# A decoder layer on eight cores: cross attention by pairs of heads, key copies moved on Pool, and new orders in the tail

## The diff under test

TensorE's loop does units 6 to 11 in three periods of a pair each: two units of scores, two units of transposes, then both halves of one group's outputs. VectorE and ScalarE follow with orders to match. Pool makes both halves of the odd key copy behind the rotation, and clears `q_z` behind the group norm's roots. In the tail the turned x of each tile goes to two banks with a count for each, and the last hidden products of the second tile are split around the first transposes of the hidden rows.

```diff
--- before.py
+++ after.py
@@ -261,6 +261,7 @@
         H_BANK = ((2, 3, 4, 5), (0, 1, 6, 7))
         HT_BANK = ((2, 3, 4, 2), (0, 1, 6, 0))
         FY_BANK = (5, 7)
+        XT_BANK = ((0, 6), (0, 7))
         HR_ON = (("dve", "pool", "pool", "dve"), ("dve", "act", "pool", "dve"))
         HQ_ON = (("dve", "dve", "act", "act"), ("dve", "act", "dve", "act"))
         R_BANK, Z_BANK = (7, 0), (7, 1)
@@ -530,13 +531,11 @@
 
             def odd_keys(rows, n):
                 pool.wait_ge(k_lo_done, 2 * KC)
-                pool.wait_ge(qk_cos_done, 2 * n + 2)
+                pool.wait_ge(qk_cos_done, 4)
                 pool.tensor_copy(k_o[rows, :, :], raw(k_e[DK:2 * DK, :, :])).then_inc(k_turn, 1)
                 pool.wait_ge(k_turn, n + 1)
 
             for u in range(4):
-                if u == 2:
-                    odd_keys(slice(0, DK), 0)
                 pool.wait_ge(tab_in[u // 2], 16)
                 pool.wait_ge(qk_raw_done, u + 1)
                 if u >= 2:
@@ -544,9 +543,9 @@
                 table = tab[:, 2 * (u // 2), 2 * (u % 2):2 * (u % 2) + 2, :].rearrange("p c t -> p (c t)")
                 pool.tensor_tensor(qk_cos[:, u % 2, :], qk_raw[:, u % 2, :], table, ALU.mult).then_inc(qk_cos_done, 1)
             pool.wait_ge(qk_rot, 4)
-            pool.memset(raw(q_z[:, :, :, :]), 0.0)
             w_split_lo(13)
             pool.wait_ge(w_lo_pool, 1)
+            odd_keys(slice(0, DK), 0)
             odd_keys(slice(DK, 2 * DK), 1)
             pool.tensor_copy(k_e[DK:2 * DK, :, :], raw(k_e[0:DK, :, :])).then_inc(k_dup, 1)
             pool.wait_ge(k_dup, 1)
@@ -558,6 +557,7 @@
                 pool.wait_ge(root_in, g + 2)
                 pool.tensor_tensor(gn_rs[:, g], gn_ve[:, g], mhalf[:TT, 0:8].rearrange("p (t h) -> p t h", t=2), ALU.pow).then_inc(gn_rstd, 1)
 
+            pool.memset(raw(q_z[:, :, :, :]), 0.0)
             for t in range(NT):
                 pool.wait_ge(b_var, t + 1)
                 pool.sem_inc(held_pool, 1)
@@ -757,17 +757,17 @@
             y_copy(0)
             bv_copy(NST - 2)
             in_order((y_copy, 1), (f, 13), (q_split, 0), (f, 14), (exp, 0), (exp, 1), (q_split, 1), (f, 15), (exp, 2), (bv_copy, NST - 1),
-                     (exp, 3), (exp, 4), (f_sign, 0), (pt_copy, 3), (exp, 5), (o_copy, 0), (exp, 6), (f_sign, 1),
-                     (pt_copy, 5), (exp, 7), (o_copy, 1), (exp, 8), (f_sign, 2), (pt_copy, 7), (exp, 9), (o_copy, 2), (f_sign, 3), (exp, 10), (f_sign, 4),
-                     (pt_copy, 9), (exp, 11), (o_copy, 3), (exp, 12), (pt_copy, 11), (r_copy, 0), (exp, 13), (f_sign, 5),
+                     (exp, 3), (exp, 4), (f_sign, 0), (pt_copy, 3), (exp, 5), (o_copy, 0),
+                     (exp, 6), (exp, 7), (pt_copy, 5), (f_sign, 1), (o_copy, 1), (exp, 8), (exp, 9), (pt_copy, 7), (f_sign, 2), (o_copy, 2),
+                     (exp, 10), (exp, 11), (pt_copy, 9), (f_sign, 3), (o_copy, 3), (exp, 12), (f_sign, 4), (pt_copy, 11), (r_copy, 0), (exp, 13), (f_sign, 5),
                      (pt_copy, 12), (exp, 14), (f_sign, 6), (f_sign, 7), (f_sign, 11), (f_sign, 12), (pt_copy, 13), (o_copy, 5), (exp, 15), (x2_copy, 0), (pt_copy, 14), (pt_copy, 15), (o_copy, 6), (r_copy, 1))
             table(ACT.Gelu)
 
             def x_quant(t, halves=(0, 1)):
-                act.wait_ge(f_xt_full, t + 1)
                 for half in halves:
                     part = slice(half * KC // 2, (half + 1) * KC // 2)
-                    act.activation(xq_t[:, part, t * TT:(t + 1) * TT], P[:, 6 + t, 0:KC * TT].rearrange("p (c n) -> p c n", c=KC)[:, part, :], ACT.Identity, bias=magic[:, 1:2]).then_inc(f_xt, 1)
+                    act.wait_ge(f_xt_full, 2 * t + half + 1)
+                    act.activation(xq_t[:, part, t * TT:(t + 1) * TT], P[:, XT_BANK[t][half], 0:KC * TT].rearrange("p (c n) -> p c n", c=KC)[:, part, :], ACT.Identity, bias=magic[:, 1:2]).then_inc(f_xt, 1)
 
             def r_column(t):
                 act.wait_ge(rr_zero, 3)
@@ -969,8 +969,10 @@
                 dve.wait_ge(sc_full, u + 1)
                 dve.tensor_reduce(negmax[:, t, h:h + 1], score_row(u), AX.X, ALU.max, negate=True).then_inc(max_done, 1)
 
-            def pt_copy(u):
-                for half in range(1 if u in COPY_ON_ACT else 2):
+            def pt_copy(u, halves=(0, 1)):
+                for half in halves:
+                    if half == 1 and u in COPY_ON_ACT:
+                        continue
                     dve.wait_ge(pt_full, 2 * u + half + 1)
                     if u >= PT_SLOTS:
                         dve.wait_ge(*pt_free((u - PT_SLOTS) // 2))
@@ -1018,13 +1020,20 @@
             pt_copy(1)
             row_max(4)
             pt_copy(2)
-            for u in range(3, 12):
+            row_max(5)
+            pt_copy(3)
+            f_mean(1)
+            for g in range(3, 6):
+                row_max(2 * g)
+                pt_copy(2 * g - 2, (0,))
+                row_max(2 * g + 1)
+                pt_copy(2 * g - 2, (1,))
+                if g == 5:
+                    sums_inverse(0)
+                pt_copy(2 * g - 1)
+            for u in (10, 11):
                 row_max(u + 2)
                 pt_copy(u)
-                if u == 3:
-                    f_mean(1)
-                if u == 9:
-                    sums_inverse(0)
             on_norm(0)
             on_last(0)
             row_max(14)
@@ -1430,12 +1439,21 @@
             cross_scores(4)
             transposes(2)
             cross_outputs(0, 0)
-            for u in range(3, 12):
+            cross_scores(5)
+            transposes(3)
+            pe.wait_ge(*pt_copied(2, 1))
+            weight_sums(1)
+            cross_outputs(0, 1)
+            for g in range(3, 6):
+                cross_scores(2 * g)
+                cross_scores(2 * g + 1)
+                transposes(2 * g - 2)
+                transposes(2 * g - 1)
+                cross_outputs(g - 2, 0)
+                cross_outputs(g - 2, 1)
+            for u in (10, 11):
                 cross_scores(u + 2)
                 transposes(u)
-                if u == 3:
-                    pe.wait_ge(*pt_copied(2, 1))
-                    weight_sums(1)
                 if u == 11:
                     turned_sums(0)
                 cross_outputs((u - 2) // 2, u % 2)
@@ -1460,8 +1478,9 @@
             def turned_x(t):
                 pe.wait_ge((f_xr_act, f_xr_dve)[t], 1)
                 for c in range(KC):
-                    m = pe.transpose(P[:, 6 + t, c * TT:(c + 1) * TT], cr[:, t, c * 128:(c + 1) * 128], idn[:TT, :TT])
-                m.then_inc(f_xt_full, 1)
+                    m = pe.transpose(P[:, XT_BANK[t][c // 2], c * TT:(c + 1) * TT], cr[:, t, c * 128:(c + 1) * 128], idn[:TT, :TT])
+                    if c % 2 == 1:
+                        m.then_inc(f_xt_full, 1)
 
             def turned_r(t):
                 pe.wait_ge(f_rx, t + 1)
@@ -1512,8 +1531,9 @@
             hidden(0, NH - 1, range(KC // 2, KC))
             for n in range(NH - 1):
                 hidden(1, n)
+            hidden(1, NH - 1, range(KC // 2))
             turned_h(0, 0)
-            hidden(1, NH - 1)
+            hidden(1, NH - 1, range(KC // 2, KC))
             turned_h(0, 1)
             down(0, 0)
             turned_h(0, 2)
```

## The computation

```python
x = x + _L0_attn_ref(_layernorm(x), w_qkv, w_gated, w_proj, decay)       # 8 heads, rotation of q and k, decay mask
x = x + _L0_xattn_ref(_layernorm(x), ctx_768, Wq, Wk, Wv, Wo, bo)
x = x + _L0_ffn_ref(_layernorm(x), w1, b1, w2, b2, gamma, beta)

def _L0_xattn_ref(x, context, Wq, Wk, Wv, Wo, bo):
    # q, k, v: 8 heads of 64
    sim = jnp.einsum('bihd,bjhd->bhij', q, k) * SCALE
    attn = jax.nn.softmax(sim, axis=-1)
    out = jnp.einsum('bhij,bjhd->bihd', attn, v)
    return out.reshape(B, Nq, HEADS * DIM_HEAD) @ Wo + bo

def _L0_ffn_ref(x, w1, b1, w2, b2, gamma, beta):
    h = qlinear(layernorm(x, gamma, beta), w1, b1)    # rows rounded to 8 bits, weights to -1, 0, 1
    h = jax.nn.gelu(h, approximate=False)
    return qlinear(h, w2, b2)
```

## Where the time went without the edit

| | us |
|---|---|
| median of 3 runs (168.09 to 168.44) | 168.28 |
| the profiled execution's own time | 168.62 |
| its span (slowest core; cores 164.5 to 166.8) | 166.8 |
| PE busy | 159.7 (96%) |
| DVE busy | 113.2 (68%) |
| ACT busy | 113.9 (68%) |
| POOL busy | 72.5 (43%) |
| row maximum of one unit, L970, DVE | 0.937 |
| exponential of one unit, L736, ACT | 0.885 |
| copy of one half of `pt`, L977, DVE | 0.498 |
| Sign pass over one weight piece, L695, ACT | 1.144 |

### One profiled run, no edit

One profiled execution on the slowest core, in us unless ns is written; L12 is line 12 of the kernel. 1 busy time (PEld: TensorE's weight loads), 2 busy tenths in 40 slices (PEclk: granted clock), 3 DMA queues, 4 the chain that ended last, 5 costly groups with the idle time before them and its releaser, 6 DMA issues.

```text
span 166.8 us, 3087 instructions; the slowest of 8 cores (164.5 to 166.8 us)
## 1 busy us (share of the span) xinstructions
PE 159.7 (96%) x1114; PEld 131.2 (79%) x1114; DVE 113.2 (68%) x240; ACT 113.9 (68%) x203; POOL 72.5 (43%) x78
## 2 busy tenths in 40 slices
PE   7898999998999999999999999999999999899991
PEld 7897999975899998877779987888886675566660
DVE  0378993999962599878271669766883591889931
ACT  5356674393447748799945695779959779888630
POOL 2832600973469942600011659998105107127500
PEclk9999999999999999999999999999999999999999
DMA  5899999899999999994799947998996000400002
GB/s 93 211 266 322 340 318 304 289 282 227 313 282 300 338 295 346 331 330 120 200 280 176 359 164 211 224 320 213 239 241 244 0 4 0 126 0 0 4 20 90
DMA packets 11711, 35.12 MB, mean 211 GB/s; under 512 B 1848, under 2 KB 3520, under 8 KB 11584
## 3 DMA queue, kind: packets, MB, share of 16 engines
q1 hardware_dynamic: 11664, 34.93, 71.1%
q10 hardware_dynamic: 32, 0.00, 0.0%
HBM read 34.43 MB, written 0.47 MB: 209 GB/s over the span
## 4 chain that ended last, share of the span: by engine, by line
PE 73%; DVE 2%; issue 1%; ACT 0%
PE psum L72 8%; PE psum L74 8%; PE psum L73 8%; PE psum L1390 7%; PE psum L1377 7%; PE psum L1356 4%; PE psum L1479 4%; PE psum L1334 4%; PE psum L1417 4%; PE psum L1500 4%; PE psum L1360 3%; PE psum L1245 2%; PE psum L1493 2%; PE psum L1235 2%; DVE w_lo L834 1%; PE psum L1485 1%
## 5 line engine op out<-in xcount | busy, mean ns | idle before, releaser
L834 DVE TENSOR_TENSOR w_lo<-w_raw,w_hi 128x1024 fp32r<-128x1024 f32 x16 | 22.1, 1393 | 2.7 <-ACT w_hi L640 2.7
L640 ACT ACTIVATE w_hi<-w_raw 128x1024 fp32r<-128x1024 f32 (+1 forms) x18 | 18.4, 1037 | 6.8 <-DMA w_raw<-in_w_split 6.8
L970 DVE TENSOR_REDUCE small<-psum 112x1 f32<-112x750 f32 x16 | 14.9, 937 | 7.7 <-PE psum L1360 7.7
L736 ACT ACTIVATE prob<-psum,small 112x750 f32<-112x750 f32 x16 | 14.2, 885 | 6.5 <-DVE small L970 5.3
L72 PE MATMUL psum<-xt_hi,w_hi 128*128 128x224 f32 x64 | 17.8, 279 | 0.0
L73 PE MATMUL psum<-xt_lo,w_hi 128*128 128x224 f32 x64 | 17.6, 275 | 0.0
L74 PE MATMUL psum<-xt_hi,w_lo 128*128 128x224 f32 x64 | 17.5, 274 | 0.0
L573 POOL TENSOR_SCALAR f_raw<-f_raw,wq_inv 128x1024 f32<-128x1024 f32 x12 | 13.3, 1119 | 9.0 <-DVE o_f L1004 5.2
L691 ACT ACTIVATE f_raw<-f_raw 128x1024 f32<-128x1024 f32 x16 | 16.7, 1047 | 0.0
L695 ACT ACTIVATE w_q<-f_raw,magic 128x1024 bf16<-128x1024 f32 x12 | 13.6, 1144 | 0.0
L1377 PE MATMUL psum<-idn,prob 112*125 112x112 f32 x96 | 13.2, 273 | 0.1
(11 more groups left out here) (186 smaller groups left out, 425.6 us busy)
## 6 DMA issues: line engine op xcount, KB each, us to landing
f_raw<-in_w_ffn SPq DMA_DIRECT2D x28, 512.0 KB, 7.8
w_raw<-in_w_split SPq DMA_DIRECT2D x19, 512.0 KB, 8.4
w_raw<-in_w_ffn SPq DMA_DIRECT2D x4, 512.0 KB, 9.6
tab<-in_xpos SPq DMA_DIRECT2D x2, 896.0 KB, 12.2
dmat<-pw_scr SPq DMA_DIRECT2D x1, 1127.0 KB, 9.3
wq_f<-in_w_split SPq DMA_DIRECT2D x2, 512.0 KB, 9.8
w_raw<-in_w_split SPq DMA_DIRECT2D x6, 128.0 KB, 5.1
ctx_raw<-in_ctx_t SPq DMA_DIRECT2D x3, 188.0 KB, 5.1
```

The costliest lines, as they stand in the source:

```text
L640: act.activation(flat(w_hi, n), flat(w_raw, n), ACT.Copy).then_inc(w_hi_done, 1)
L736: act.activation(prob[:, u % PROB_SLOTS, :], score_row(u), ACT.Exp, bias=negmax[:, t, h:h + 1], accum_out=rsum[:, t, h:h + 1]).then_inc(ex ...
L834: dve.tensor_tensor(flat(w_lo, n), flat(w_raw, n), raw(flat(w_hi, n)), ALU.subtract).then_inc(w_lo_dve, 1)
L970: dve.tensor_reduce(negmax[:, t, h:h + 1], score_row(u), AX.X, ALU.max, negate=True).then_inc(max_done, 1)
```

## Expected

TensorE was taken to set the pace where the change acts. 168.28 - 1.0 (pairs) + 0.2 (transpose stall) - 0.05 (tail) = 167.4 us, expected between 166.9 and 168.2.

## On the chip

The kernel needs nearly the same time, 0.49% more.

| | before | after |
|---|---|---|
| median of nine runs, us | 168.32 (167.99 to 168.61) | 169.13 (168.45 to 170.13) |
| ratio after / before, 95% interval | | 1.0049 (1.0026 to 1.0071) |
| profiled execution's own time, us | 168.62 | 168.45 |
| its span, slowest core, us | 166.8 | 166.7 |

One run of the nine, in which one die had a lower granted clock, took 190.68 us and is left out of the range and the ratio, as is one of 190.27 us among the ten of the kernel with the pairs alone. The change costs 0.5%, 0.8 us, where 0.9 us less was forecast.

A forecast was written before the change was run, and what follows sets the result against it.

The forecast's parts named there:

- the one that priced Pool's part at nothing: Pool's key copies and rotation: moving the copies behind the rotation was counted as no gain and no loss.
- the later copies end before the group norm needs Pool: Pool ahead of the group norm: the moved key copies were claimed to finish in time, so no cost was counted.
- its row of Pool's rotation: Profile row of Pool's rotation: after the key copy, Pool's next multiply still waited 1.19 us for VectorE.
- did not hold the rotation: Pool's rotation: the key copy between its multiplies was claimed not to delay it, so moving it counted nothing.
- The pairs: Cross attention on TensorE: handling heads in pairs takes 4.17 us for 4.50; three pairs save 1.0 us.
- The removed changeovers: TensorE around output products in cross attention: each pair drops one changeover of 0.19 us and one of 0.14.
- The stall of the fourth transposed half: Cross attention transposes: the fourth half reuses the first's bank, costing 0.05 to 0.1 us a pair, 0.2 us in all.
- The second head's late maximum and exponential: VectorE and ScalarE in a pair: exponential ends about 4.5 us in, before scores need its bank at about 5.0.
- The tail: Last part of the kernel: the change there was claimed to gain 0.05 us at most.
- The split banks: Tail, first tile's quantised x: two banks can halve TensorE's wait of 0.53 us.
- absorbed, as said: Tail: the next transposes wait for VectorE's rounding of the second tile, ending the gain at 0.05 us at most.
- the shift of the hidden products: Tail, around the first turned tile: claimed to remove no wait on the chain.

## Review

### Why the prediction was wrong

The forecast was 167.4 us from 168.3; measured 169.13, ratio 1.0049 (1.0026 to 1.0071). The step that failed is the one that priced Pool's part at nothing.

**Main cause: Pool's key copies behind an awaited weight piece.** The prediction said that the later copies end before the group norm needs Pool, and gave no row for it. They don't. On the core that its row of Pool's rotation is from, a weight piece that Pool has to split ahead of these copies was ready when Pool came. After the change Pool is through the rotation at about 41 us and waits for that piece until 48.8; only then do all three key copies of 2.7 us run, one more than before, and Pool's next weight split, its last ahead of the roots, ends at 61.7 us instead of 58.3. Pool's pause ahead of the roots of the group norm had been 2.4 us on that core, and only 0.96 on another: that was all the room for one more copy. Moving the clearing of 1.6 us out of the way gave little back, as the piece was split at 48.8 us for 49.0 before. TensorE then waited 1.2 us for the normalised heads on that core and on three others, and on none before. With Pool's part alone the kernel took 168.93 us, ratio 1.0072 (1.0043 to 1.0100); with everything but Pool's part 167.35 us, ratio 0.9970 (0.9947 to 0.9994). With the same two copies put behind the rotation but ahead of the awaited piece it took 167.43 us, ratio 0.9990 (0.9960 to 1.0020), and TensorE's wait was gone. It is the place behind the transfer that costs; the clearing, which there too stood behind the roots, doesn't.

The prediction also read its row of Pool's rotation wrongly: the key copy between the rotation multiplies "did not hold the rotation", since Pool's next multiply waited 1.19 us for VectorE after it. VectorE was late because of the copy: its own multiply took 2.40 us beside the copy, 0.62 to 0.86 without it, on every core. This misreading doesn't show in the time: a kernel with the rotation free of the copy and the copies in a harmless place took 167.43 us, one with the copy in its old place 167.35, both with the new pairs and tail.

**Most of the size is a meeting of Pool and VectorE.** Where Pool's last split ahead of the roots took its usual 1.27 us, a core lost 0 to 0.5 us, the 0.5 where VectorE took the wait instead. The cores that lost 1.3 to 1.6 us are just those on which this split ran into a split of VectorE's: 2.13 to 2.34 us instead of 1.27. On the slowest core that is 0.86 of the 1.3 us; the other 0.4 to 0.5 is then the lateness of the copies themselves, an estimate, as no run left the copies there and took the meeting away. In the profiled executions of the changed kernel and of Pool's part alone that is four cores of eight each time, and the time is the slowest core's. With this split moved behind the first roots it met VectorE there, on every core (1.90 us), and the kernel took 168.75 us, ratio 1.0030 (1.0005 to 1.0055). The 2.13 us (1.0 of wait while VectorE's split ran to its end, then 1.1) agree with what the Trainium skill, page "SBUF — State Buffer", section "Who interferes with whom", states: a VectorE instruction with two SBUF inputs and a GpSimd instruction that reads SBUF exclude each other for a whole instruction, and the order of issue decides who waits. Another row fits less well: VectorE's split that began 1.0 us before the end of Pool's root on eight columns took 1.71 us, only 0.5 over its usual 1.20.

**The pairs: right in kind, over-sized.** The removed changeovers were as read: 0.53 us for the first two score matmuls after outputs against 0.34, and 1.30 us for 24 outputs against 1.44, 0.33 us a pair. The Trainium skill, page "TensorEngine Tiling (Array Packing)", section "Key Properties", says that a change of tiling mode drains the engine; that fits, as the outputs use 64-column tiles and their neighbours don't, but no run took the tiles away. The stall of the fourth transposed half was put at 0.05 to 0.1 us a pair and measured 0.20: this term of the sum was too small. A pair takes 4.35 us, not 4.2 to 4.3, and the stage gave 0.3 to 0.4 us, not 0.8. When ScalarE copied the first half, 0.06 us sooner against the transposes, the twelve took 1.43 us instead of 1.49: the stall goes with the bank's copy. The prediction set the copy's end against the transposes, but what waits is the weight load ahead of them, due 0.1 us earlier: the copy ended 0.15 us behind it, and the load began 0.06 us later. The second head's late maximum and exponential held nobody, as forecast.

**The tail: the gain was real, and the step on it half wrong.** The split banks cut a wait from 0.53 to 0.34 us, and the next transposes waited 0.15 for VectorE's rounding: absorbed, as said. But the shift of the hidden products, "removes no wait on the chain", did remove one. Before (the chain that ended last):
```profile
151.69 0.57 PE psum L1493 x4
```
After:
```profile
151.60 0.43 PE psum L1498 x2
152.03 0.39 PE psum L1512 x4
```
The first four transposes of the hidden rows took 0.57 us when the rounded rows came just before them, and 0.39 with half of the last product ahead. The tail is 0.2 us shorter in the changed kernel (0.05 was forecast), and 21.3 us as before where its orders were left alone.

**The sum as it came out**, for a core where the two engines meet: +1.3 to 1.4 us at the heads, -0.3 to 0.4 in the pairs, -0.2 in the tail, together +0.7 to 0.9; measured +0.81. The medians add up likewise: +1.2 us with Pool's part alone and -0.4 with all but it. The way named as the strongest to the slower side, ScalarE falling behind in the pairs, played no part; its price of 169.3 us was also short of its own terms, as three periods of 0.5 us more than the old ones make 169.8.

### What to carry to other kernels

Work moved behind an instruction that waits for a transfer starts when the transfer lands, not where the old trace has a gap: ask when the engine will next be free for that work, and read the pause ahead of the next urgent instruction on every core, not on one. Put movable work into the wait, ahead of the awaited piece. Where VectorE reads two SBUF operands while Pool reads SBUF, a shift of 1 us can make them meet, and the cost was nearly a whole instruction. The slowest of eight cores is timed, so a meeting on some of them is enough. And a wait for VectorE behind a Pool instruction doesn't clear that instruction: look whether VectorE's own was stretched by it.

### What the runs showed of the hardware

- Pool and VectorE held each other up for nearly whole instructions: Pool's split 1.27 to 2.13 us when VectorE had begun 0.2 us earlier, VectorE's split 1.20 to 2.27 us when Pool had begun 0.08 us earlier. A VectorE operation on 112x8 took 1.25 us for 0.16 behind a Pool split. VectorE's decay multiplies, with one operand in PSUM, took 0.38 us beside Pool's split as without it. Beside Pool's key copy, which reads one SBUF operand, VectorE's rotation multiply took 2.40 us for 0.62.
- TensorE's weight load for the first transpose into a PSUM bank began 0.05 to 0.06 us after the end of the copy out of that bank, and was due about 0.1 us ahead of the transpose. Transposes right behind the rounding of their rows took 0.18 us more, the difference of 0.57 and 0.39.
- A block of output matmuls in 64-column tiles takes 0.14 us beside what goes with their number (0.72 us for twelve, 1.30 for 24), and the first two scores behind it 0.19 us more (0.53 for 0.34).
